# A chunked state-space convolution: projections with standing matrices, and the state's decay off TensorE

## What was changed

The matrices of the projection stand as weights, and the transposed inputs stream: in one product those of four chunks (512 columns, chunks 0 to 3, in a bank ps_new) or three (384 columns, chunks 4 to 6, in a bank ps_old). Two matrices with three passes each make six products per bank, twelve per channel. The projections come out with modes on the partitions. The state stays in that layout as plain float32 (SF): its decay is a complex product element by element, in which VectorE scales the state by the real part and adds the projection (Tr), ScalarE multiplies the other half's rows by the imaginary part (Zr, two operations), and VectorE adds both. ScalarE then copies the high part and GpSimd subtracts for the low part. The decay matrix, its streams, the copy from PSUM and the seven transposes per channel are gone. Two chunks' outputs, one old and one new, share a bank of ps_y (two banks instead of four) and are merged by one predicated copy of 512 columns instead of two of 256. GpSimd's generation of matrices is cut in pieces between its subtractions.

ScalarE, VectorE and TensorE, the core of the diff:

```diff
-                def state_copy(d, old):
-                    eng.wait_ge(y_ready, y_no(k, d, old) + 1)
-                    eng.activation(ST[:, copy_no(pk, d, old) % 2, :], ps_y[y_no(pk, d, old) % 4][:, CH:CH + P],
-                                   ACT.Copy).then_inc(copied, 1)
+                def rotate(d, old):
+                    p, src = place(d, old), place(*source(k, d, old)[1:])
+                    r = u if old else (u + 1) % UNROLL
+                    if not old and d == 1:
+                        eng.wait_ge(s_first, k + 2)
+                        if first(k):
+                            eng.wait_ge(lam_ready, LAM_FIRST)
+                        elif u >= 2:
+                            eng.wait_ge(lam_ready, quad_of(q) * 4 + (LAM_FIRST + 2 if u == 3 else LAM_FIRST))
+                    else:
+                        eng.wait_ge(s_next, rotation_no(*source(k, d, old)) + 1)
+                    for half in (slice(0, N), slice(N, P)):
+                        other = slice(N, P) if half.start == 0 else slice(0, N)
+                        eng.activation(Zr[half, p, :], SF[other, src, :], ACT.Copy, scale=lam[other, r, 1:2]).then_inc(rotated, 1)
 
                 def state_hi(d, old):
-                    n, pn = turn_no(k, d, old), turn_no(pk, d, old)
-                    eng.wait_ge(turned, n + 1)
-                    eng.activation(S[:, pn % 4, 0, :], ps_state[pn % 2][:, 0:P], ACT.Copy).then_inc(s_hi, 1)
+                    if d == 0 and not old:
+                        eng.wait_ge(s_first, k + 2)
+                    else:
+                        eng.wait_ge(s_next, rotation_no(k, d, old) + 1)
+                    if not first(k):
+                        eng.wait_ge(y_ready, y_no(k, 0) + 1 if d == 3 else y_no(k - 1, d + 1) + 1)
+                    eng.activation(S[:, place(d, old), 0, :], SF[:, place(d, old), :], ACT.Copy).then_inc(s_hi, 1)
 
                 if not first(k):
-                    eng.wait_ge(y_ready, k * 8 + 4)
+                    eng.wait_ge(y_ready, y_no(k - 1, 1) + 1)
                 for d in range(4):
-                    if not (first(k) and d == 0) and not (final(k) and d > 0):
-                        state_hi(d, False)
-                    if d > 0 and not first(k) and d < 3:
-                        state_copy(d, True)
+                    for old in handoffs(k, d):
+                        if old or d > 0:
+                            rotate(d, old)
                     if exists(k, 2):
                         for g in INPUT_GROUPS[d]:
                             split_hi(group_no(k, g), group_no(pk, g) % 2, u_hi(g, (u + 2) % UNROLL))
-                    if d == 0 and not first(k):
-                        state_copy(d, True)
+                    if d == 2 and exists(k, 3):
+                        if not first(k):
+                            eng.wait_ge(y_ready, y_no(k - 1, 3) + 1)
+                        q_hi_of(k + 3, (u + 3) % UNROLL)
+                    for old in handoffs(k, d):
+                        state_hi(d, old)
                     if d == 3 and exists(k, 3):
                         split_hi(group_no(k, 4), group_no(pk, 4) % 2, TPK[:, (u + 3) % UNROLL, 0, CH:])
-                    if not first(k) and d < 3:
-                        state_hi(d, True)
-                    if not final(k):
-                        state_copy(d, False)
...
-                def state_lo(d, old):
-                    n, pn = turn_no(k, d, old), turn_no(pk, d, old)
-                    eng.wait_ge(s_hi, n + 1)
-                    eng.tensor_tensor(S[:, pn % 4, 1, :], ps_state[pn % 2][:, 0:P], S[:, pn % 4, 0, :].bitcast(F32),
-                                      ALU.subtract).then_inc(s_split, 1)
-
-                def output(channel_place, c, number):
-
-
-                    cols = slice(CH * c, CH * (c + 1))
-                    eng.copy_predicated(x_sb[channel_place][:, cols], mask[:, cols], ps_y[number % 4][:, 0:CH]).then_inc(y_out, 1)
+                def first_state():
+                    eng.wait_ge(new_projected, k + 2)
+                    eng.tensor_copy(SF[:, place(0, False), :], ps_new[(u + 1) % 2][:, 0:P]).then_inc(s_first, 1)
+
+                def scale(d, old):
+                    p, src = place(d, old), place(*source(k, d, old)[1:])
+                    r = u if old else (u + 1) % UNROLL
+                    if old and d == 0:
+                        eng.wait_ge(old_projected, k + 1)
+                    if not old and d == 1:
+                        eng.wait_ge(s_first, k + 2)
+                        if first(k):
+                            eng.wait_ge(lam_ready, LAM_FIRST)
+                        elif u >= 2:
+                            eng.wait_ge(lam_ready, quad_of(q) * 4 + (LAM_FIRST + 2 if u == 3 else LAM_FIRST))
+                    else:
+                        eng.wait_ge(s_next, rotation_no(*source(k, d, old)) + 1)
+                    projected = ps_old[u % 2] if old else ps_new[(u + 1) % 2]
+                    eng.scalar_tensor_tensor(Tr[:, p, :], SF[:, src, :], lam[:, r, 0:1], projected[:, P * d:P * (d + 1)],
+                                             ALU.mult, ALU.add).then_inc(scaled, 1)
+
+                def next_state(d, old):
+                    n, p = rotation_no(k, d, old), place(d, old)
+                    eng.wait_ge(scaled, n + 1)
+                    eng.wait_ge(rotated, n * 2 + 2)
+                    eng.tensor_tensor(SF[:, p, :], Tr[:, p, :], Zr[:, p, :], ALU.add).then_inc(s_next, 1)
+
+                def output(ku, kd, number):
+
+                    eng.wait_ge(y_ready, number + 1)
+                    eng.memset(waited[:, kd:kd + 1], 0.0)
+                    halves = [h for h in range(2) if not (h == 0 and first(ku)) and not (h == 1 and final(ku))]
+                    v = u if kd < 3 or ku is k else (u + 3) % UNROLL
+                    old, new = x_all[:, v, CH * (4 + kd):CH * (5 + kd)], x_all[:, (v + 1) % UNROLL, CH * kd:CH * (kd + 1)]
+                    bank = ps_y[kd % 2]
+                    if len(halves) == 2:
+                        both_ = bass.AP(old.tensor, old.offset, [list(old.ap[0]), [new.offset - old.offset, 2], [1, CH]])
+                        ins = eng.copy_predicated(both_, mask[:, kd, :, :], bank[:, :].rearrange("p (h n) -> p h n", h=2))
+                    else:
+                        h = halves[0]
+                        ins = eng.copy_predicated(new if h else old, mask[:, kd, h, :], bank[:, CH * h:CH * (h + 1)])
+                    ins.then_inc(y_out, 1)
 
                 for d in range(4):
-                    if not (first(k) and d == 0) and not (final(k) and d > 0):
-                        state_lo(d, False)
-                        if d == 0:
-                            output(u, 3, 3)
+                    for old in handoffs(k, d):
+                        if old or d > 0:
+                            scale(d, old)
                         else:
-                            output((u + 1) % UNROLL, d - 1, y_no(pk, d - 1, False))
-                    if d == 2 and exists(k, 3):
-                        q_lo_of((u + 3) % UNROLL)
+                            first_state()
+                    if d > 0:
+                        output(k, d - 1, y_no(k, d - 1))
+                    for old in handoffs(k, d):
+                        if old or d > 0:
+                            next_state(d, old)
+                    if d == 0 and u == 3 and q is not None:
+                        decay_scalars(q + 1, slice(0, UNROLL - 1))
...
-                        state_lo(d, True)
-                        output(u, 4 + d, y_no(pk, d, True))
-                    if d == 1 and exists(k, 3):
+                    if d == 2 and exists(k, 3):
                         k_lo_of(k + 3, (u + 3) % UNROLL)
-                    if d == 3 and u == 0 and q is not None:
-                        decay_scalars(q + 1)
+                        q_lo_of((u + 3) % UNROLL)
                     if d == 3 and exists(k, 3):
                         matrices_lo(group_no(k, 4), group_no(pk, 4) % 2, (u + 3) % UNROLL)
                     for piece in table_pieces(k, u, d, q):
                         reduce_and_magnitudes(1 if first(k) else q + 2, piece)
-                if not first(k):
-                    eng.wait_ge(y_ready, y_no(k, 3, True) + 1)
-                    eng.memset(waited[:, :], 0.0)
-                    output(u, 7, y_no(pk, 3, True))
+                output(k, 3, y_no(k, 3))
 
             each_step(eng, step)
 
...
-            def first_block(bank, r, c):
-
-                n = CH + P if c < NCH - 1 else CH
-                product(bank[:, 0:n], [U[r][i][:, 2 * c, :] for i in range(2)],
-                        [TPK[:, r, i, 0:n] for i in range(2)], True)
-
-            def second_block(bank, r, c, passes=range(3)):
-
-                if c < NCH - 1:
-                    rhs = [TPK[:, r, i, 0:CH + 2 * P].rearrange("p (a n) -> p a n", n=P)[:, 0:4:3, :] for i in range(2)]
```

(172 more changed lines are left out.)

110 lines of the change are left out of this document (46 added, 64 removed).

## What the kernel has to compute

```python
def _get_kernel(log_dt, C, log_A_real, A_imag, length):
    Cc = C[..., 0] + 1j * C[..., 1]
    dt = jnp.exp(log_dt)
    A = -jnp.exp(log_A_real) + 1j * A_imag
    dtA = A * dt[:, None]
    P = dtA[:, :, None] * jnp.arange(length, dtype=jnp.float32)
    Cs = Cc * (jnp.exp(dtA) - 1.0) / A
    K = 2.0 * jnp.einsum('hn,hnl->hl', Cs, jnp.exp(P)).real
    return K
...
mask = (jnp.arange(Lq) < length[:, None]).astype(u.dtype)
u_m = u * mask[:, None, :]
kernel = _get_kernel(log_dt, C, log_A_real, A_imag, Lq)
n = 2 * Lq
k_f = jnp.fft.rfft(kernel, n=n)
u_f = jnp.fft.rfft(u_m, n=n)
y = jnp.fft.irfft(u_f * k_f, n=n)[..., :Lq]
y = y + u_m * D[:, None]
return y * mask[:, None, :]      # the result is x + this
```

## The kernel as it stood

| what | value |
|---|---|
| time before, median of 3 | 1741.51 us (1741.46 to 1741.79) |
| profiled execution, its own time | 1741.18 us |
| its span in the profile | 1739.5 us |
| TensorE matmul (PE) busy | 1702.5 us, 98%, 12164 instructions |
| VectorE (DVE) busy | 1298.4 us, 75%, 3538 instructions |
| ScalarE (ACT) busy | 976.1 us, 56%, 2965 instructions |
| GpSimd (POOL) busy | 745.4 us, 43%, 1538 instructions |
| chain that ended last | PE 97%, DVE 2% |
| granted TensorE clock | 1.00 |
| four channels in the middle, 800.00 to 852.80 us | PE 52.80, DVE 39.77, ACT 30.19, POOL 23.17 us busy |

### Profiler output for the unedited kernel

One profiled execution on the slowest core, in us unless ns is written; L12 is line 12 of the kernel. 1 busy time (PEld: TensorE's weight loads), 2 busy tenths in 40 slices (PEclk: granted clock), 3 DMA queues, 4 the chain that ended last, 5 costly groups with the idle time before them and its releaser, 6 DMA issues.

```text
span 1739.5 us, 44283 instructions
## 1 busy us (share of the span) xinstructions
PE 1702.5 (98%) x12164; PEld 1688.3 (97%) x12164; DVE 1298.4 (75%) x3538; ACT 976.1 (56%) x2965; POOL 745.4 (43%) x1538
## 2 busy tenths in 40 slices
PE   3999999999999999999999999999999999999998
PEld 2999999999999999999999999999999999999998
DVE  7777777777777777777777777777777777777774
ACT  3555555555555555555555555555555555555553
POOL 5445434444444444344444344444444443544430
PEclk9999999999999999999999999999999999999999
DMA  3455655655555555455445545545554554555453
GB/s 91 139 169 187 181 181 173 188 182 173 190 180 180 180 181 189 165 190 186 174 177 186 187 166 192 182 175 187 177 187 169 187 192 167 186 180 184 166 195 128
DMA packets 81183, 306.58 MB, mean 176 GB/s; under 512 B 10897, under 2 KB 48402, under 8 KB 48530
## 3 DMA queue, kind: packets, MB, share of 16 engines
q1 hardware_dynamic: 81170, 306.42, 51.6%
HBM read 167.90 MB, written 138.48 MB: 176 GB/s over the span
## 4 chain that ended last, share of the span: by engine, by line
PE 97%; DVE 2%; ACT 0%; issue 0%; SPq 0%; DMA 0%; POOL 0%; ACTq 0%; DVEq 0%; POOLq 0%
PE ps_y L795 76%; PE ps_split L821 13%; PE ps_state L866 6%; PE ps_split L813 2%; PE ps_split L814 1%; DVE pair L635 0%; DVE pair L629 0%; DVE dve_prod L273 0%; ACT state_t L517 0%; DVE readout_real L691 0%; DMA d_in<-in_L_cond_D 0%; DVE state L750 0%; DVE red L572 0%; DVE e_t L592 0%; ACT readout_real L493 0%
## 5 line engine op out<-in xcount | busy, mean ns | idle before, releaser
L795 PE MATMUL ps_y<-readout_decay,state 128*128 128x384 f32 (+1 forms) x2688 | 658.5, 353 | 3.2 <-DVE state L750 3.2
L293 POOL TENSOR_TENSOR readout_decay<-fold,lam_s 128x128 fp32r<-128x128 f32 x254 | 97.9, 407 | 861.1 <-PE ps_y L795 861.1
L523 ACT ACTIVATE state<-ps_state 128x128 fp32r<-128x128 f32 x896 | 247.1, 276 | 384.5 <-PE ps_state L866 375.1
L757 DVE COPY_PREDICATED x<-mask,ps_y 128x256 f32<-128x256 uint8 x1024 | 450.7, 440 | 0.4 <-issue 0.4
L795 PEld LDWEIGHTS ps_y<-readout_decay,state 128*128 128x128 f32 x2688 | 422.9, 191 | 4.2 <-DVE state L750 4.2
L750 DVE TENSOR_TENSOR state<-ps_state,state 128x128 fp32r<-128x128 f32 x896 | 260.5, 291 | 217.9 <-ACT state L523 216.6
L517 ACT ACTIVATE state_t<-ps_y 128x128 f32<-128x128 f32 x896 | 248.3, 277 | 235.0 <-PE ps_y L795 235.0
L821 PE MATMUL ps_split<-ident,x 128*128 128x128 f32 x2048 | 289.8, 274 | 4.2 <-POOL u0lo L422 3.6
L821 PEld LDWEIGHTS ps_split<-ident,x 128*128 128x128 f32 x2048 | 244.5, 142 | 14.4 <-POOL u0lo L422 4.4
L866 PE MATMUL ps_state<-ident,state_t 128*128 128x128 f32 x896 | 247.0, 276 | 1.5 <-ACT state_t L517 1.5
L795 PE MATMUL ps_y<-toeplitz_proj_k,u0hi 128*128 128x256 f32 (+2 forms) x1024 | 235.7, 313 | 0.6 <-issue 0.6
(11 more groups left out here) (144 smaller groups left out, 2615.6 us busy)
## 6 DMA issues: line engine op xcount, KB each, us to landing
x<-in_x SPq DMA_DIRECT2D x128, 1024.0 KB, 5.5
out<-x SPq DMA_DIRECT2D x127, 1024.0 KB, 4.4
toeplitz_proj_k<-k_pad SPq DMA_DIRECT2D x256, 128.0 KB, 4.1
k_pad<-toeplitz_proj_k SPq DMA_DIRECT2D x128, 32.0 KB, 2.0
out<-x SPq DMA_DIRECT2D x1, 640.0 KB, 3.0
out<-x SPq DMA_DIRECT2D x3, 128.0 KB, 1.7
c_in<-in_L_cond_C SPq DMA_DIRECT2D x1, 64.0 KB
k_pad<-zero SPq DMA_DIRECT2D x1, 64.0 KB, 11.9
```

The source lines that it names most:

```text
L293: eng.tensor_tensor(QL[:, r, i, NQ:NQ + P].rearrange("p (a m) -> p a m", a=2), m, v[:, i, :, :], ALU.mult).then_inc(gen_ready, 1)
L523: eng.activation(S[:, pn % 4, 0, :], ps_state[pn % 2][:, 0:P], ACT.Copy).then_inc(s_hi, 1)
L757: eng.copy_predicated(x_sb[channel_place][:, cols], mask[:, cols], ps_y[number % 4][:, 0:CH]).then_inc(y_out, 1)
L795: ins = eng.matmul(dst, lhs[i == 2], rhs[i == 1], start=first and i == 0, stop=i == 2, skip_group_check=True)
```

## Measured

The kernel now needs 2.0% more time.

The changed kernel takes 1776.88 us (median of 4 runs, 1776.0 to 1778.07) against 1741.49 us before: ratio 1.0203, 95% interval 1.0186 to 1.0221. It is slower by 35 us, where 1,642 us were forecast: clear of noise, though the interval leaves open whether by more than 2%.

A forecast was written before the change was run, and what follows sets the result against it. TensorE was taken to bound the steady part at 13.2 us per channel; saving about 1.0 us per channel gave a bound near 1,617 us, plus about 25 us of new waits: 1,642 us, 8 times in 10 between 1,610 and 1,705.

The forecast's parts named there:

- a TensorE stream shorter by 1.0 us per channel: TensorE per channel: 3.4 us of products and transposes removed, twelve projection products added; net about 1.0 us, 125 us over 128.
- 0.2 us of new waits: Per channel, added because four engines in fixed order run near their limit; about 25 us in all.
- VectorE's predicted 11.5 us per channel: VectorE loses 5.6 us and gains 7.1, rising from 9.9 to about 11.5 us of a 12.2 us channel.
- the twelve projection products: Added on TensorE per channel: six of 384 columns, 1.0 us, and six of 512 at an estimated 0.226 each, 1.4 us.
- The bound that the prediction put near 1,617 us: TensorE's bound for the whole kernel after the net saving of 125 us, before any new waits.
- The rival named in the prediction: VectorE's and ScalarE's queues stall each other in the state's chain: 13.9 us per channel, about 1,830 us; chance of slower 0.10.

## Review

### Why the prediction was wrong

The change was forecast to take the kernel from 1741 to 1,642 us, by a TensorE stream shorter by 1.0 us per channel and 0.2 us of new waits; it made it slower, 1776.88 us.

- **The main cause is that TensorE now waits for VectorE, 1.09 us per channel and 139 us in all.** The loop handles four channels in four steps, which take 12.65, 13.15, 13.10 and 15.25 us. TensorE's own instructions need at most 12.45 us in each: so long is the shortest step in a run that changed ScalarE's instructions alone. The state's chain now crosses VectorE, ScalarE, VectorE, ScalarE and GpSimd, and its instructions stand in the same fixed-order queues as the splits and merges that TensorE needs. The state itself is in time: TensorE waited 1.2 us for GpSimd's subtraction in the whole kernel. What comes late is the work queued around it. The largest part was isolated. ScalarE copied the state before it split the generated matrices, so ScalarE waited for VectorE's sum, VectorE for ScalarE's split, and TensorE for VectorE's part of that split. With these two ScalarE instructions exchanged and nothing else the kernel took 1716.37 us, 60 us less and 1.4% below the kernel before: with that order the change is a gain.
- **The step that failed is "I add 0.2 us per channel of new waits: about 25 us".** No measured row stood behind the 0.2; it measured 139 / 128 = 1.09 us per channel. VectorE's predicted 11.5 us per channel was right (46.61 / 4 = 11.65 us over four steps), but a total that fits under TensorE's does not say whether each piece is there when TensorE asks for it.
- **The gain of TensorE's stream was forecast too large as well, by nearly a quarter.** The stream fell from 13.22 to 12.45 us per channel, 0.77 and not 1.0. Most of the difference is the twelve projection products, priced 2.4 us: they took 1.47 + 1.10 = 2.57, which is 0.245 us for one of 512 columns where 0.226 was estimated, and 0.183 for one of 384 where 0.173 was read. The bound that the prediction put near 1,617 us lies near 1741 - 99 = 1,642 us. The forecast time could have been met only with no new wait at all.
- **The rival named in the prediction**, that VectorE's and ScalarE's queues stall each other in the state's chain, was what happened. It was priced at 1,830 us, 89 us above the kernel before; the kernel came out 35 us above it.
- **The other 79 us of waits have three smaller sources.** About 16 us are GpSimd's: with the exchange above and GpSimd's work on the tables shortened, the time went from 1716.37 to 1700.64 us. About 37 us (1.15 x 32) lie in the step in which ScalarE also makes the sines of the tables. VectorE's own load is not the cause there: with the exchange and VectorE's work on the tables shortened the kernel took 1713.80 us, and that step stayed at 13.80. The trace shows ScalarE almost without a pause ahead of that wait, and with its two rotations per state made one, in the changed kernel, the time fell by 38 us, to 1739.13. That ScalarE explains all of the 37 us is argued, not shown. The rest, 0.2 us in every step (26 us), is TensorE's wait for VectorE's low part of the readout. With the exchange made, it went in two of the four steps when TensorE took up the generated matrices later, but the kernel then took 1723.18 us, as another step grew.
- **What the chain of waits suggested did not hold as the main cause.** It gave GpSimd 47%, most of it for the subtractions and the generation of matrices. But TensorE hardly waits for the subtractions, and shortening GpSimd's work on the tables gave 16 us. Moving the subtractions back to VectorE, which adds there what it takes off GpSimd, made the kernel slower, 1815.03 us.
- **Fewer output banks are not the cause by themselves.** The change left two banks of ps_y for outputs instead of four. TensorE's weight loads waited 19.4 us in all for a merge to empty one, only in the longest of the four steps, and 0.7 us once the two ScalarE instructions were exchanged.

### What to carry to other kernels

When work leaves the engine that bounds a kernel, price the waits as well: write down, for each new instruction, what stands behind it in its queue and who waits for that. Look for pairs in which engine A waits for B and B, further down, for A; where the work is independent, the instruction whose input is ready earlier goes first. Count each step of the loop against TensorE's new bound: an average over steps hides that one of four carries most of the loss. Take that bound from the distances between starts and not from busy time, which showed 12.61 of 12.65 us in a step that still held a wait of 0.2.

### What the runs showed of the hardware

A sum on VectorE of 128 x 128 float32 took 402 ns on average with both operands in SBUF, and 280 ns with one in PSUM, beside the same work on GpSimd. Two such sums, and GpSimd at the same time, in the trace after:

```profile
815.87 1.35 DVE L793 TENSOR_TENSOR state_f<-state_scaled,state_rotated 128x128 f32<-128x128 f32 x2
```

```profile
815.76 1.30 POOL L291 TENSOR_TENSOR prod<-xg_tab,y_tab 128x272 f32<-128x272 f32 x2 [0.17 <-POOL powers L295]
```

The pair takes 1.35 us and ends at 817.22, just after GpSimd's products (817.06); elsewhere in the trace a pair takes 0.53. The Trainium skill, page "SBUF — State Buffer", section "Who interferes with whom", says that a VectorE instruction with two SBUF inputs contends with a GpSimd instruction that reads SBUF; this trace agrees. With one operand in PSUM VectorE's busy time fell by 87 us and the kernel's time by 7.

A rotation on ScalarE of 64 x 128 took 400 ns, one over 128 rows 391 ns, and a plain copy of 128 x 128 from SBUF 303 ns: half the rows are no faster, and the scale read from memory costs about 0.1 us. The Trainium skill, page "ScalarE: Activation LUTs", section "What ACT_TABLE_LOAD costs", puts a pointer operand at about 93 ns; the 88 to 97 ns here agree.
